# A binarised convolution's first pair of images in two row parts, with filler products ahead of it

## The chip, the cores and the metric

The kernel runs on the eight cores of one Trainium2 chip, the same program on each. Every core gets all 32 images, its own four first, computes the convolution block for the whole batch (batch normalisation needs the statistics of all images), and then attention and experts for its own four. Nothing is exchanged between cores. The metric is the device time of the slowest core, in microseconds (us), as the median of several runs.

## What is computed

`x` is 32 images of 128 channels and 28 x 28 points, in float32. Cut to what matters:

```python
out = conv3x3(binarize(x), binarize(w1))          # binarize: +1 where >= 0, else -1
out = clip(batchnorm(out, gamma1, beta1), -1, 1)  # over all 32 images
out = conv3x3(binarize(out), binarize(w2)) + x
x = clip(batchnorm(out, gamma2, beta2), -1, 1)
t = tokens of x                                   # 784 tokens of 128 channels per image
t = t + banded_attention(layernorm(t))
t = t + top2_of_8_experts(layernorm(t))
```

The change lies at the very start: the first pair of images and the first convolution.

## The kernel before

**Two images per pass.** The 32 images are 16 pairs. VectorE packs a pair into one float16 image: the sign of the first as plus or minus about 1, and that of the second as 0 or 2047, so that one pass of matmuls convolves both and the two results are taken apart by rounding. `sign_pair(g)` waits for pair g's load and makes the two bit images (lines 949 and 950), `pack(c, g)` adds them into the middle of a 30 x 30 padded image, one of a ring of three (line 959).

**The first convolution.** `conv(0, g)` runs 18 matmuls on TensorE (line 1319): nine taps for the upper 14 rows of the result, then nine for the lower 14, each with 392 columns, into one of four PSUM bank pairs (`psA`, `psW`, `psF`, `psX`). The upper 14 rows need the upper 15 rows of the image, the lower 14 need the rest too. ScalarE then rounds (line 732), keeps the second image (738) and sums squares (742); VectorE decodes the first image (`low_image`, line 965) and takes statistics (977).

**The start of each queue.** SP issues the first convolution's weights (line 561), pairs 0 to 7 (line 558), the second convolution's weights, pairs 8 to 15, and the rest, all in one queue. TensorE first multiplies a buffer of zeros, `squares`, 12 times into a PSUM bank that is not read (`warm_up`, line 1292), then turns the binarised first weights with nine transposes (`turn_weights`, line 1304), which ScalarE copies to SBUF (lines 725 and 726), and then waits for the packed pair 0 and for these weights. VectorE clears `squares` (984), makes the signs of the weights (944), and then `sign_pair` and `pack` for pairs 0 and 1 before it enters the loop of pairs.

**After it.** When the 16 pairs are through, TensorE turns the second weights (line 1304 again) and multiplies unused data while the statistics are finished; then come the second convolution and, by a hand-made list of steps, attention and experts. In that list the steps `keep_warm` are further unused products (line 1292).

Of the kernel before, what the change touches and what calls it, by code (L numbers as in the profile page):

```python
# [24 lines left out]
ALU = mybir.AluOpType  # L25
# [7 lines left out]
P = 128  # L33
CORES = 8
IMAGES, SIDE = 32, 28
T = SIDE * SIDE
# [4 lines left out]
PAIRS = IMAGES // 2  # L41
LAST = PAIRS - 1
LATE_W2 = 8

WARM_UP = (12, 22, 20, 12)
GAP_1, GAP_2 = (26, 10), 9

LOW_SUMMED = range(1, LAST - 2, 2)
# [3 lines left out]
HIGH = 2047.0  # L52
CENTRE = (HIGH + 1.0) / 2.0
# [31 lines left out]
POOL_ADDS = (2,5)  # L85
SPREAD_RING = 3
PIECES = 2
SPLIT_T1 = (2, 3, 4, 5, 6, 7)
SPLIT_RING = 2
SPLIT_DOWN = ((2, 1), (2, 4), (2, 6), (3, 1), (3, 4), (3, 6), (4, 1), (4, 4), (4, 6), (5, 1), (5, 4), (5, 6), (6, 1), (6,  # L90
# [123 lines left out]
def build(nc, x, w1, w2, gamma1, beta1, gamma2, beta2, Wt, Wx, bh, Wa, ba, router_w,  # L214
          fw1, fb1, fw2, fb2, out):
    x_d = x.rearrange("n c h w -> c n (h w)")
    out_d = out.rearrange("n c h w -> c n (h w)")

    with ExitStack() as ctx:
# [3 lines left out]
        def ps(name, shape, dt=F32):  # L223
            return ctx.enter_context(nc.psum_tensor(name, shape, dt))

        def sem(name):
            return ctx.enter_context(nc.semaphore(name))
# [61 lines left out]
        xres, at = shared(arena, 0, [P, IMAGES, T])  # L289
        conv1, at = shared(arena, at, [P, IMAGES, T], F16)  # L290
        pads, at = shared(arena, at, [P, PAD_RING, PAD * PAD], F16)
        bits, at = shared(arena, at, [P, 2, 2 * T], F16)
        rounded, at = shared(arena, at, [P, 2, T])
        squares, at = shared(arena, at, [P, T], BF16)
# [66 lines left out]
        psX = ps("psX", [P, 2, 512])  # L361
# [9 lines left out]
        s_pool = sem("pool_const_step")  # L371
        s_dve = sem("dve_step")
        s_zeros = sem("zeros_ready")
        s_bits = sem("bits_ready")
        s_cwbin = sem("conv_w_binarised")
        s_cwT = sem("conv_w_transposed")
        s_cwok = sem("conv_w_ready")
        s_rowsT = sem("rows_transposed")
        s_x = [sem(f"x_pair{g}_loaded") for g in range(PAIRS)]
        s_padok = sem("pad_ready")  # L380
        s_conv = sem("conv_done")
        s_rounded = sem("high_rounded")
# [70 lines left out]
        def img(pad):  # L453
            return pad.rearrange("p (r c) -> p r c", c=PAD)

        def rows_of(v):
            return v.rearrange("p (r c) -> p r c", c=SIDE)
# [97 lines left out]
        @block.sync  # L555
        def _(sp):
            def load_x(g):
                sp.dma_start(xres[:, 2 * g:2 * g + 2, :], x_d[:, 2 * g:2 * g + 2, :]).then_inc(s_x[g], 16)

            for c, w in enumerate((w1, w2)):  # L560
                sp.dma_start(cw_raw[c], w.rearrange("o i a b -> o (i a b)")).then_inc(s_cw[c], 16)
# [4 lines left out]
            n = 0  # L566
# [357 lines left out]
        def _(dve):  # L924
            v_ = nc.vector
# [20 lines left out]
            def sign_pair(g):  # L946

                dve.wait_ge(s_x[g], 16)
                v_.tensor_scalar(bits[:, g % 2, 0:T], xres[:, 2 * g, :], 0.0, CENTRE, ALU.is_ge, ALU.subtract)
                v_.tensor_scalar(bits[:, g % 2, T:], xres[:, 2 * g + 1, :], 0.0, HIGH, ALU.is_ge,  # L950
                                 ALU.mult).then_inc(s_bits, 1)

            def pack(c, g):

                dve.wait_ge(s_bits, c * PAIRS + (c + 1) * (g + 1))
                n = c * PAIRS + g
                if n >= PAD_RING:
                    dve.wait_ge(s_conv, 2 * (n - PAD_RING + 1))
                v_.tensor_tensor(img(pads[:, n % PAD_RING, :])[:, 1:1 + SIDE, 1:1 + SIDE], rows_of(bits[:, g % 2, 0:T]),  # L959
                                 rows_of(bits[:, g % 2, T:]), ALU.add).then_inc(s_padok, 1)  # L960
# [23 lines left out]
            v_.memset(squares, 0.0).then_inc(s_zeros, 1)  # L984
            sign_w(0)
            dve.wait_ge(s_pool, POOL_PADS)
            for g in range(2):
                sign_pair(g)
                pack(0, g)
            for g in range(LAST):  # L990
                if g == LATE_W2 + 2:
                    sign_w(1)
# [59 lines left out]

            def place_high(g):

                dve.wait_ge(s_bits, PAIRS + 2 * g + 1)
                v_.tensor_scalar(bits[:, g % 2, T:], bits[:, g % 2, T:], HIGH, CENTRE, ALU.mult,
                                 ALU.subtract).then_inc(s_bits, 1)

# [226 lines left out]
        def _(pe):  # L1285
# [3 lines left out]
            def warm_up(passes, bank, weights, rows_):  # L1289

                for _ in range(passes):
                    mm(bank[:, 0:HALF], weights, rows_[:, 0:HALF], start=True, stop=True)

            pe.wait_ge(s_zeros, 1)
            warm_up(WARM_UP[0], psX[:, 0, :], squares[:, 0:P], squares)
            pe.wait_ge(s_pool, POOL_IDENT)
# [3 lines left out]
            def turn_weights(c, bank):  # L1300
                pe.wait_ge(s_cwbin, c + 1)
                for k in range(TAPS):
                    dst = bank[:, k // 8, :].bitcast(BF16)[:, (k % 8) * P:(k % 8 + 1) * P]
                    ins = tr(dst, by_tap[:, k, :], ident_bf[:, :])
                ins.then_inc(s_cwT, 1)

            turn_weights(0, psW)
            pe.wait_ge(s_cwok, 1)

            def conv(c, g):  # L1310

                n = c * PAIRS + g
                pe.wait_ge(s_padok, n + 1)
                if g >= SLOTS_A:
                    pe.wait_ge(s_resid[0] if c else s_low, 2 * (g - SLOTS_A + 1))
                dst, pad = conv_ps[g % SLOTS_A], img(pads[:, n % PAD_RING, :])
                for b in range(2):
                    for k in range(TAPS):
                        ins = mm(dst[:, b, 0:HALF], cw[:, c, k * P:(k + 1) * P],  # L1319
                                 pad[:, b * ROWS + k // 3:b * ROWS + k // 3 + ROWS, k % 3:k % 3 + SIDE],  # L1320
                                 start=(k == 0), stop=(k == TAPS - 1))
                    ins.then_inc(s_conv, 1)
# [235 lines left out]
```

## Time and profile before

| what | us |
|---|---|
| median of 3 runs (lowest, highest) | 290.41 (289.76, 290.54) |
| the profiled execution | 290.32 |
| its longest span, core 6 | 288.6 |
| spans of all cores | 286.0 to 288.6 |
| busy on core 6: TensorE, VectorE, ScalarE, GpSimd | 261.4, 242.6, 212.1, 57.4 |

A span goes from a core's first to its last instruction. Busy time adds up what an engine's instructions took. In the rows, PE is TensorE, DVE is VectorE, ACT is ScalarE, SPq is the queue in which SP issues its DMAs, and L1319 is line 1319 of the kernel before. `x18` behind a row means that 18 instructions in a row are merged; the row's time then runs from the first start to the last end, and since matmuls are pipelined, neighbouring rows can overlap by a little. Most buffers lie in one SBUF tensor and carry its name, `arena`.

### The profile page before, as it was taken

The numbers are of one execution on the slowest core, as the hardware profiler recorded it, in microseconds if no ns is written. First come the engines' busy times: TensorE is split into PE (matmuls) and PEld (weight loads), VectorE is DVE, ScalarE is ACT, GpSimd is POOL, SyncE is SP. The second block draws the span as 40 slices with busy tenths as digits, with TensorE's granted clock in tenths as the row PEclk, the third lists the DMA queues.
The fourth block names the chain that finished last, engine by engine and source line by source line (L and its number), as shares of the span: only waits on it lengthen the run. The fifth ranks groups of instructions, "written<-read, shape, count | busy, mean of one in ns | idle before, by whom it ended". The sixth has DMA issues, their size and how long they took to land.

```text
span 288.6 us, 5082 instructions; the slowest of 8 cores (286.0 to 288.6 us)
## 1 busy us (share of the span) xinstructions
PE 261.4 (91%) x1671; PEld 152.6 (53%) x1671; DVE 242.6 (84%) x597; ACT 212.1 (73%) x396; POOL 57.4 (20%) x72
## 2 busy tenths in 40 slices
PE   6499999998999999987887687889999999999995
PEld 2255555564555555544652243465665657666552
DVE  1448999997799999966899899788879889897884
ACT  1139999895279999998689589779775757856852
POOL 8200000003200000001756368131052110103000
PEclk9999999999999999999999979999999999999999
DMA  6999999100000000000000000071616344541670
GB/s 160 294 330 324 324 318 319 33 0 2 0 0 5 0 0 2 0 0 5 0 3 0 0 2 0 2 217 20 215 16 239 94 160 150 185 172 26 231 279 28
DMA packets 11786, 30.00 MB, mean 104 GB/s; under 512 B 2184, under 2 KB 5360, under 8 KB 11760
## 3 DMA queue, kind: packets, MB, share of 16 engines
q1 hardware_dynamic: 11760, 29.69, 31.8%
q8 instruction: 13, 0.21, 0.3%
q14 instruction: 13, 0.11, 0.1%
HBM read 27.98 MB, written 1.71 MB: 103 GB/s over the span
## 4 chain that ended last, share of the span: by engine, by line
PE 59%; DVE 12%; ACT 11%; DMA 8%; issue 6%; POOL 3%; DVEq 0%; SPq 0%; ACTq 0%; POOLq 0%
PE psA L1319 10%; PE psX L1527 8%; PE psF L1319 6%; PE psW L1319 6%; PE psX L1319 6%; DMA arena<-token_weights 4%; ACT arena L845 3%; DMA arena<-in_x_dram 3%; ACT arena L742 2%; PE psA L1453 2%; PE psA L1502 1%; PE psF L1418 1%; DVE arena L525 1%; PE psX L1502 1%; PE psX L1504 1%
## 5 line engine op out<-in xcount | busy, mean ns | idle before, releaser
L742 ACT ACTIVATE arena<-arena 128x784 bf16<-128x784 f32 (+1 forms) x52 | 44.0, 847 | 0.4
L1527 PE MATMUL psX<-arena,w2f 128*128 128x392 f32 x92 | 37.4, 504 | 0.2 <-DVE arena L1268 0.2
L1268 DVE TENSOR_TENSOR arena<-arena 128x392 f32<-128x392 f32 x64 | 34.4, 566 | 2.5 <-issue 0.8
L1319 PE MATMUL psA<-arena 128*128 128x392 f16 x144 | 28.4, 355 | 5.6 <-DVE arena L959 5.6
L738 ACT ACTIVATE arena<-arena 128x784 f16<-128x784 f32 (+1 forms) x34 | 27.5, 810 | 0.4
L845 ACT ACTIVATE arena<-arena,bh 128x1568 f32<-128x1568 f32 x16 | 24.6, 1594 | 1.7 <-DVE arena L525 1.7
L1319 PE MATMUL psX<-arena 128*128 128x392 f16 x144 | 25.8, 332 | 0.1
L1319 PE MATMUL psW<-arena 128*128 128x392 f16 x144 | 25.8, 332 | 0.0
L1319 PE MATMUL psF<-arena 128*128 128x392 f16 x144 | 25.8, 332 | 0.0
L663 POOL TENSOR_TENSOR bnv<-bnv,neg_half 128x1 f32<-128x1 f32 x2 | 1.2, 576 | 118.7 <-DVE bnv L1026 118.7
L1319 PEld LDWEIGHTS psA<-arena 128*128 128x128 f16 x144 | 14.6, 103 | 18.2 <-issue 8.9
L917 ACT ACTIVATE arena<-psA,rwT 128x392 f32<-128x392 f32 x32 | 18.7, 583 | 3.2 <-DVE arena L1268 1.6
L917 ACT ACTIVATE arena<-psX,rwT 128x392 f32<-128x392 f32 x32 | 18.6, 582 | 2.5 <-PE psX L1504 2.5
L713 POOL TENSOR_TENSOR arena<-arena,neg_half 98x4 f32<-98x4 f32 x8 | 9.3, 1159 | 54.3 <-DVE arena L1207 54.2
L1319 PEld LDWEIGHTS psX<-arena 128*128 128x128 f16 x144 | 13.9, 97 | 10.8 <-DVE arena L959 0.5
L1319 PEld LDWEIGHTS psW<-arena 128*128 128x128 f16 x144 | 14.0, 97 | 10.5 <-issue 0.2
L1319 PEld LDWEIGHTS psF<-arena 128*128 128x128 f16 x144 | 14.0, 97 | 10.4
L732 ACT ACTIVATE arena<-psA 128x784 f32<-128x784 f32 x8 | 6.6, 826 | 17.5 <-PE psA L1319 17.0
L1527 PEld LDWEIGHTS psX<-arena,w2f 128*128 128x128 f32 x92 | 15.8, 190 | 6.2 <-issue 1.2
L959 DVE TENSOR_TENSOR arena<-arena 128x784 f16<-128x784 f16 x32 | 18.3, 572 | 0.6
L1063 DVE SCALAR_TENSOR_TENSOR arena<-arena 128x784 f32<-128x784 f32 x16 | 15.5, 969 | 1.0 <-ACT arena L732 1.0
L1418 PE MATMUL psF<-arena,wa 128*32 128x392 f32 x128 | 13.8, 509 | 2.6 <-ACT arena L845 2.6
(220 smaller groups left out, 603.9 us busy)
## 6 DMA issues: line engine op xcount, KB each, us to landing
arena<-in_x_dram SPq DMA_DIRECT2D x16, 784.0 KB, 18.9
arena<-token_weights SPq DMA_DIRECT2D x16, 784.0 KB, 7.4
out_dram<-arena SPq DMA_DIRECT2D x8, 196.0 KB, 8.1
arena<-in_L_conv_w_dram SPq DMA_DIRECT2D x2, 576.0 KB, 13.1
w1f<-in_L_ffn_w_dram SPq DMA_DIRECT2D x1, 512.0 KB, 17.2
w2f<-in_L_ffn_w_dram SPq DMA_DIRECT2D x1, 512.0 KB, 17.5
token_weights<-arena SPq DMA_DIRECT2D x8, 12.2 KB
bh<-in_L_attn_bh_dram SPq DMA_DIRECT2D x4, 0.1 KB
```

The lines of the kernel that those rows point to most:

```text
L713: g_.tensor_tensor(rstd2[:, n % 2, :], lvar2[:, n % 2, :], neg_half[0:TOK, 0:LT], ALU.pow).then_inc(s_rstd2, 1)
L732: a_.activation(halves_of(rounded[:, g % 2, :])[:, h0:h1], conv_ps[g % SLOTS_A][:, h0:h1, 0:HALF], ACT.Copy, scale=1.0 / HIGH, bias=ROUND_ ...
L738: a_.activation(halves_of(conv1[:, 2 * g + 1, :])[:, h0:h1], halves_of(rounded[:, g % 2, :])[:, h0:h1], ACT.Copy, bias=-ROUND_EVEN, accum_ ...
L742: return a_.activation(squares, v, ACT.Square, accum_out=sums[:, 1, n:n + 1])
L845: a_.activation(v, v, ACT.Tanh, bias=bh4[:, 0:1]).then_inc(s_tanh, 1)
L917: a_.activation(hidden[:, v % HIDDEN_RING, :], up[v % 2][:, 0:HALF], ACT.Gelu, bias=rwT[:, 1, j:j + 1], scale=1.0 / W_SCALE).then_inc(s_ge ...
L959: v_.tensor_tensor(img(pads[:, n % PAD_RING, :])[:, 1:1 + SIDE, 1:1 + SIDE], rows_of(bits[:, g % 2, 0:T]), rows_of(bits[:, g % 2, T:]), AL ...
L1063: v_.scalar_tensor_tensor(xres[:, n, :], rounded[:, g % 2, :], ROUND_EVEN, xres[:, n, :], ALU.subtract, ALU.add, accum_out=sums[:, 0, at:a ...
L1268: v_.tensor_tensor(weighed[:, v % WEIGHED_RING, :], hidden[:, v % HIDDEN_RING, :], spread[:, b % SPREAD_RING, j * HALF:(j + 1) * HALF], AL ...
L1319: ins = mm(dst[:, b, 0:HALF], cw[:, c, k * P:(k + 1) * P], pad[:, b * ROWS + k // 3:b * ROWS + k // 3 + ROWS, k % 3:k % 3 + SIDE], start=( ...
L1418: ins = mm(psF[COLS * c:COLS * (c + 1), 0, 0:HALF], w_, h[:, (BLOCKS * b + j) % RING, at_:at_ + HALF], start=(j == 0), stop=(j == BLOCKS - 1))
L1527: mm(acc[:, 0:HALF], w2f[:, j, :], weighed[:, v % WEIGHED_RING, :], start=False, stop=(j == EXPERTS - 1)).then_inc(s_down, 1)
```

## The change

The load of pair 0 is cut into two DMAs: the upper 15 rows (`TOP` = 420 of 784 points) of both images with a semaphore of their own, `s_xtop`, then the lower 13 rows. VectorE makes signs and packs for the upper rows, then for the lower ones, and then goes on with pair 1. `conv(0, 0)` waits for the upper rows only (`s_padtop`) and, ahead of its tenth matmul, for the lower ones. Between the turning of the first weights and pair 0, TensorE runs ten more products of `squares` (`START_WARM`). Since pair 0 no longer counts in `s_bits`, the counts waited for in `pack` and `place_high` are one lower.

```diff
+START_WARM = 10
+TOP = (SIDE // 2 + 1) * SIDE
...
-        s_bits = sem("bits_ready")
+        s_bits, s_part = sem("bits_ready"), sem("first_pair_bits_ready")
+        s_xtop, s_padtop = sem("x_top_rows_loaded"), sem("pad_top_rows_ready")
...
             def load_x(g):
-                sp.dma_start(xres[:, 2 * g:2 * g + 2, :], x_d[:, 2 * g:2 * g + 2, :]).then_inc(s_x[g], 16)
+                if g == 0:
+                    sp.dma_start(xres[:, 0:2, 0:TOP], x_d[:, 0:2, 0:TOP]).then_inc(s_xtop, 16)
+                    sp.dma_start(xres[:, 0:2, TOP:], x_d[:, 0:2, TOP:]).then_inc(s_x[g], 16)
+                else:
+                    sp.dma_start(xres[:, 2 * g:2 * g + 2, :], x_d[:, 2 * g:2 * g + 2, :]).then_inc(s_x[g], 16)
...
             def pack(c, g):
-                dve.wait_ge(s_bits, c * PAIRS + (c + 1) * (g + 1))
+                dve.wait_ge(s_bits, c * PAIRS + (c + 1) * (g + 1) - 1)
...
-            for g in range(2):
-                sign_pair(g)
-                pack(0, g)
+            for rows_, ready in (((0, TOP), s_xtop), ((TOP, T), s_x[0])):
+                dve.wait_ge(ready, 16)
+                t0, t1 = rows_
+                v_.tensor_scalar(bits[:, 0, t0:t1], xres[:, 0, t0:t1], 0.0, CENTRE, ALU.is_ge, ALU.subtract)
+                v_.tensor_scalar(bits[:, 0, T + t0:T + t1], xres[:, 1, t0:t1], 0.0, HIGH, ALU.is_ge,
+                                 ALU.mult).then_inc(s_part, 1)
+                dve.wait_ge(s_part, 2 if t0 else 1)
+                v_.tensor_tensor(img(pads[:, 0, :])[:, 1 + t0 // SIDE:1 + t1 // SIDE, 1:1 + SIDE], rows_of(bits[:, 0, t0:t1]),
+                                 rows_of(bits[:, 0, T + t0:T + t1]), ALU.add).then_inc(s_padok if t0 else s_padtop, 1)
+            sign_pair(1)
+            pack(0, 1)
...
             def place_high(g):
-                dve.wait_ge(s_bits, PAIRS + 2 * g + 1)
+                dve.wait_ge(s_bits, PAIRS + 2 * g)
...
             turn_weights(0, psW)
+            warm_up(START_WARM, psX[:, 0, :], squares[:, 0:P], squares)
             pe.wait_ge(s_cwok, 1)
             def conv(c, g):
                 n = c * PAIRS + g
-                pe.wait_ge(s_padok, n + 1)
+                if n == 0:
+                    pe.wait_ge(s_padtop, 1)
+                else:
+                    pe.wait_ge(s_padok, n + 1)
...
                 for b in range(2):
+                    if n == 0 and b == 1:
+                        pe.wait_ge(s_padok, 1)
```

TensorE at the start of the program, with the semaphores that each row waits for. Before:

```order
L1292 MATMUL psX<-arena 128x392 [waits zeros_ready]
L1292 MATMUL psX<-arena 128x392 x11
L1304 MATMUL psW<-ident_bf,arena 128x128 [waits conv_w_binarised,pool_const_step]
L1304 MATMUL psW<-ident_bf,arena 128x128 x8
L1319 MATMUL psA<-arena 128x392 [waits pad_ready,conv_w_ready]
L1319 MATMUL psA<-arena 128x392 x17
L1319 MATMUL psW<-arena 128x392 [waits pad_ready]
```

And in the changed kernel, whose line 1307 is the old 1292, 1319 the old 1304 and 1340 the old 1319:

```order
L1307 MATMUL psX<-arena 128x392 [waits zeros_ready]
L1307 MATMUL psX<-arena 128x392 x11
L1319 MATMUL psW<-ident_bf,arena 128x128 [waits conv_w_binarised,pool_const_step]
L1319 MATMUL psW<-ident_bf,arena 128x128 x8
L1307 MATMUL psX<-arena 128x392 x10
L1340 MATMUL psA<-arena 128x392 [waits pad_top_rows_ready,conv_w_ready]
L1340 MATMUL psA<-arena 128x392 x8
L1340 MATMUL psA<-arena 128x392 [waits pad_ready]
L1340 MATMUL psA<-arena 128x392 x8
L1340 MATMUL psW<-arena 128x392 [waits pad_ready]
```

The ten products stand between the transposes and pair 0 and wait for nothing; pair 0 (psA) has its wait moved to the upper rows and a second one in its middle.

VectorE at the start. Before:

```order
L944 TENSOR_SCALAR arena<-arena 128x1152 [waits conv_w1_loaded]
L949 TENSOR_SCALAR arena<-arena 128x784 [waits x_pair0_loaded,pool_const_step]
L950 TENSOR_SCALAR arena<-arena 128x784
L959 TENSOR_TENSOR arena<-arena 128x28x28 [waits bits_ready]
L949 TENSOR_SCALAR arena<-arena 128x784 [waits x_pair1_loaded]
```

And in the changed kernel:

```order
L951 TENSOR_SCALAR arena<-arena 128x1152 [waits conv_w1_loaded]
L997 TENSOR_SCALAR arena<-arena 128x420 [waits x_top_rows_loaded,pool_const_step]
L998 TENSOR_SCALAR arena<-arena 128x420
L1001 TENSOR_TENSOR arena<-arena 128x15x28 [waits first_pair_bits_ready]
L997 TENSOR_SCALAR arena<-arena 128x364 [waits x_pair0_loaded]
L998 TENSOR_SCALAR arena<-arena 128x364
L1001 TENSOR_TENSOR arena<-arena 128x13x28 [waits first_pair_bits_ready]
L956 TENSOR_SCALAR arena<-arena 128x784 [waits x_pair1_loaded]
```

Three operations over 784 points have become six over 420 and 364, all ahead of pair 1.

## Rows read from the trace of the kernel before

**Rows 1.** The cores: span, and mean granted TensorE clock

```profile
core 0: 288.0 us, clock 0.994
core 1: 286.0 us, clock 0.982
...
core 6: 288.6 us, clock 0.994
```

**Rows 2.** Core 6 in order of time: start us, us, engine line op

```profile
1.25 7.01 SPq L558 DMA_DIRECT2D arena<-in_x_dram  x8
...
1.40 4.10 PE L1292 MATMUL psX<-arena 128*128 128x392 bf16 x12 [1.40 <-DVE arena L984]
...
6.01 0.76 DVE L944 TENSOR_SCALAR arena<-arena 128x1152 bf16<-128x1152 f32 x1 [4.67 <-DMA arena<-in_L_conv_w_dram]
...
6.91 1.15 PE L1304 MATMUL psW<-ident_bf,arena 128*128 128x128 bf16 x9 [1.41 <-POOL centre L631]
...
8.10 1.02 ACT L725 ACTIVATE arena<-psW 128x1024 f16<-128x1024 bf16 x1 [6.01 <-PE psW L1304]
...
10.21 0.57 DVE L949 TENSOR_SCALAR arena<-arena 128x784 f16<-128x784 f32 x1 [3.44 <-DMA arena<-in_x_dram]
...
12.00 5.81 PE L1319 MATMUL psA<-arena 128*128 128x392 f16 x18 [3.94 <-DVE arena L959]
...
12.39 0.57 DVE L949 TENSOR_SCALAR arena<-arena 128x784 f16<-128x784 f32 x1 [0.53 <-DMA arena<-in_x_dram]
...
13.46 0.57 DVE L959 TENSOR_TENSOR arena<-arena 128x784 f16<-128x784 f16 x1
...
17.65 3.22 PE L1319 MATMUL psW<-arena 128*128 128x392 f16 x18
...
20.71 3.22 PE L1319 MATMUL psF<-arena 128*128 128x392 f16 x18
```

**Rows 3.** Busy time by stretch: cores 6 (three rows) and 1; clock third from last

```profile
12.00:14.00 2.00, 2.00 (x7) 0.91 (x8) 1.58 (x3) 0.00 (x0) 0.00 (x0) 1.00 1.03 295
...
71.00:72.60 1.60, 0.15 (x2) 0.09 (x2) 1.53 (x4) 0.00 (x0) 1.44 (x3) 1.00 0.00 0
...
168.00:171.00 3.00, 3.00 (x13) 1.20 (x15) 3.00 (x4) 2.13 (x2) 1.91 (x2) 0.50 0.00 0
...
12.00:14.00 2.00, 2.00 (x8) 0.87 (x7) 1.64 (x4) 0.00 (x0) 0.00 (x0) 0.50 1.00 329
```

**Rows 4.** In order of time: core 0 (four rows), then core 5 (three)

```profile
7.05 1.15 PE L1304 MATMUL psW<-ident_bf,arena 128*128 128x128 bf16 x9 [1.55 <-POOL centre L631]
...
11.15 5.81 PE L1319 MATMUL psA<-arena 128*128 128x392 f16 x18 [2.96 <-DVE arena L959]
...
13.55 0.57 DVE L959 TENSOR_TENSOR arena<-arena 128x784 f16<-128x784 f16 x1
...
16.80 3.22 PE L1319 MATMUL psW<-arena 128*128 128x392 f16 x18
...
6.11 0.73 PE L1304 MATMUL psW<-ident_bf,arena 128*128 128x128 bf16 x9 [1.16 <-POOL neg_half L629]
...
10.61 5.06 PE L1319 MATMUL psA<-arena 128*128 128x392 f16 x18 [3.77 <-DVE arena L959]
...
15.50 3.22 PE L1319 MATMUL psW<-arena 128*128 128x392 f16 x18
```

**Rows 5.** Second weights turned: core 1 (two rows), then core 6

```profile
15.70 3.22 PE L1319 MATMUL psW<-arena 128*128 128x392 f16 x18
...
61.89 0.70 PE L1304 MATMUL psA<-ident_bf,arena 128*128 128x128 bf16 x9
...
63.84 0.70 PE L1304 MATMUL psA<-ident_bf,arena 128*128 128x128 bf16 x9
```

**Rows 6.** DMA queue of core 6 in 47 to 49 and 10 to 40: packets, MB, share

```profile
q1 hardware_dynamic: 875, 0.61, 97.6%
...
q1 hardware_dynamic: 3181, 9.55, 98.4%
```

## The prediction, made before the changed kernel ran

> **What bounds the kernel now.** I read the list of cores first. The time is that of the slowest core, core 6 with 288.6 us; core 0 is right behind it, core 1 ends 2.6 us sooner [rows 1]. The profiled execution took 290.32 us, 1.7 us more than the longest span, and its time lies 0.1 us under the median of the runs shown. Next I read the start of core 6 in order of time [rows 2]. TensorE multiplies zeros until 5.50, turns the first weights from 6.91 to 8.06, and then stands still until 12.00, waiting for pair 0: the load of its images (landed at 10.2) and three VectorE operations (from 10.21 on). Then pair 0 takes from 12.00 to 17.65, 5.65 us, while pair 1, with the same 18 matmuls, takes 3.06 (17.65 to 20.71). That is 0.327 us per matmul, the pace of the 12 zero products ((4.10 - 0.5)/11), against 0.170: half the clock against the whole. The granted-clock column hides this on core 6, where it says 1.00 while seven matmuls start in 2 us; core 1, with eight in the same 2 us, says 0.50 [rows 3]. So TensorE is at 1.2 GHz there, and at 2.4 GHz afterwards.
>
> How long the half clock lasts comes from the same rows. With n slow matmuls, 0.327n + 0.170(18 - n) is pair 0's time: core 6 and core 0 (11.15 to 16.80) give n = 16.5, or 5.4 us of slow work; core 5 (10.61 to 15.50) gives 11.7, or 3.8 us [rows 2, 4]. So the rise came 3.8 to 5.4 us after the run of real matmuls had begun.
>
> Does time gained there reach the end? Cores are a ready experiment. Core 6 starts pair 1 at 17.65 and turns the second weights at 63.84; core 1 does so at 15.70 and 61.89 [rows 2, 5]: 46.19 us on both. From pair 1 to the end it is 271.0 on core 6, 271.2 on core 0 and 270.3 on core 1 [rows 1, 2, 4, 5]. The whole rest shifts rigidly with the start of pair 1, to within 0.9 us.
>
> **The change part by part.**
>
> *Ten zero products.* They stand behind the turning of the weights, so on core 6 from 8.06; 10 x 0.327 = 3.27 us, until about 11.35 at half clock (1.7 us in all at full clock). ScalarE's copy of the weights into SBUF, for which pair 0 waits too, follows 8.10 and took 1.02 plus a small piece [rows 2]; it hides behind them. They are in front of pair 0 on the same engine, so they hold it back if its upper rows are ready earlier. Their gain is that TensorE's run now begins at 8.06, not 12.00: by the 3.8 to 5.4 us above, the clock rises at 11.9 to 13.5.
>
> *The load in two parts.* The upper 15 of 28 rows land between the first weights (6.0) and the whole pair (10.2); by bytes at 6.0 + 4.2 x 420/784 = 8.25. There are 256 more packets, 16 on each of 16 engines. By the bandwidth rows, 875 packets of 0.7 KB took 0.976 x 16 x 2 us, 36 ns each; 3181 packets of 3.0 KB took 148 ns [rows 6]. The line through both leaves almost nothing per packet, so the price lies between 0 and a whole small packet, 16 x 36 ns = 0.57 us; I take 0.1, near the line. The extra issue on SP costs nothing: its queue had eight loads issued by 8.26, when the first pair had not landed [rows 2].
>
> *VectorE.* A sign operation takes 0.57 us for 784 elements, 0.76 for 1152 [rows 2], so 0.16 + 0.52 per thousand: 0.38 for 420, 0.35 for 364. Three for the upper rows come to 1.15 us, so these are ready at 9.4 to 9.5. The lower rows land at 10.3 and are packed by 11.4. Queued behind them are pair 1's signs, which waited for their load until 12.39 [rows 2]: covered by 1 us. Without that cover the added 0.5 us would go to pair 1. The new wait inside pair 0, nine matmuls in, comes at 12.9 at the earliest, 1.5 us after the lower rows are there; zero.
>
> *The sum on core 6.* Pair 0 begins at about 11.37, not 12.00. Rise at 11.9: 1.6 slow matmuls and 16.4 fast, pair 1 at 14.7. Rise at 13.5: 6.5 slow, 11.5 fast, 15.45. Middle 15.1, so 2.55 us earlier. *On core 0* the weights are turned at 8.20, zeros end at 11.5, rise at 12.0 to 13.6, pair 1 at 14.8 to 15.55 instead of 16.80: 1.6 us earlier in the middle. Core 6 then ends at 286.05, core 0 at 286.4, and core 0 sets the time: 286.4 + 1.7 = **288.1 us**. The floor is pair 1's own rows: packed at 14.03 on core 6 and 14.12 on core 0 [rows 2, 4], plus 0.13.
>
> Where the stall goes: TensorE then runs into pair 1's rows with about 1 us to spare, and behind that the old rhythm (TensorE back to back at 3.06 per pair) begins.
>
> *A rule that speaks against the split.* Two pairs landed 2.2 us apart (VectorE's first reads at 10.21 and 12.39) [rows 2], which is 803 KB at 365 GB/s; no start-up shows between transfers queued behind each other. The Trainium skill, DMA: Bandwidth & Descriptors, section Anatomy of one DMA, states a fixed cost of about 2 us per DMA beside the bytes (fitted on GpSimd's path); were it paid in full by the extra piece, the result would be 289.3 instead of 288.1.
>
> **The rivals.**
>
> *Clock full before pair 0.* If the zeros alone bring the clock up, pair 0 takes 3.06 from 11 or so, and pair 1's rows become the bound: 14.25 on core 0, 2.55 earlier, 285.45 + 1.7 = 287.2. For it: core 5's short slow stretch. Against: zeros last 3.3 us, under the 3.8.
>
> *The extra transfer pays a start of its own.* The first load, issued at 0.81, landed at 6.0: 5.2 us for 0.59 MB, of which 1.8 at the later 320 GB/s; so 3.4 us of start [rows 2, 6]. If the second piece delayed everything behind it by about 2 us, pair 1's rows on core 0 would be packed at 16.1, pair 1 at 16.25: 0.55 earlier, 289.2; with the full 3.4 it would be 17.6, and the time 290.8. The spacing of 2.2 us speaks against it.
>
> *The change doesn't do it.* If zeros don't count and the clock rises only after pair 0 as before, pair 0 takes 5.65 from 11.5 on core 0: 17.15, 0.35 later than now, since the zeros hold it back; core 6 gains 0.65. That is 288.35 + 1.7 = 290.1, no change. Against: core 5 turned the weights in 0.73 us, core 6 in 1.15 [rows 2, 4], so on core 5 the first zeros had brought the clock up.
>
> *Slower: the clock falls again at pauses.* The clock has fallen once after the start: 168 to 171 at 0.50 [rows 3]; (1 - 0.994) x 288.6/0.5 = 3.5 us on core 6. TensorE pauses from 71.0 to 72.6 (busy for 0.15 of 1.60) with no fall [rows 3]. Work that comes there at another time might meet a fall; each fall costs about half of that, 1.7 us, where TensorE binds. Two more give 288.1 + 3.4 = 291.5, slower; one gives 289.8; it turns the result from two on. Against: cores that begin pair 1 at 15.70, 16.80 and 17.65 run the same length from there to within 0.9 us, less than one fall. The old fall may also move off; on core 6 it lies mostly over keep_warm products, which nobody reads, so I count that as zero.
>
> **How the numbers follow.** Forecast 288.1 (287.5 to 288.7): 0.67. Pair 1's rows bind, 287.2: 0.13. Start of the extra transfer, 289.2: 0.06. Clock not brought forward, 290.1, or one more fall, 289.8: 0.10. Two falls or the whole 3.4 us, 290.8 to 291.5: 0.04. A change under 0.3% (0.87 us) can't be told from none here. So faster 0.86, same 0.11, slower 0.03 (of the last 0.04, the part above 291.3). The range 287.1 to 289.2 leaves out the last two cases and takes in the packets' 0.57.
>
> **What would show it.** Pair 0's 18 matmuls on cores 0 and 6 should start near 11.4 and span 3.3 to 4.1 us instead of 5.65; pair 1 at 14.7 to 15.6; the second weights turned 46.2 later. If pair 0 begins near 9.5, the zeros ran fast; if pair 1 starts at VectorE's pack plus 0.13, its rows bind. Pair 1's first sign later than about 12.6 on core 6 would show the transfer's price, and more stretches at 0.50 would show falls. I am wrong if pair 1 comes earlier and the span doesn't.

## The result: 1.8 us faster, 0.7 us less than forecast

| | before | changed | ratio, 95% interval |
|---|---|---|---|
| median | 290.60 us (18 runs) | 288.77 us (18 runs) | 0.9936, 0.9918 to 0.9954 |
| profiled execution | 290.32 us | 288.84 us | |
| longest span in it | 288.6 us (core 6) | 286.8 us (core 1) | |
| time around that span | 1.72 us | 2.04 us | |

The forecast was 288.1 us, in a range of 287.1 to 289.2. In this text medians of the time are over all runs; ratios, their intervals and medians over cores leave out the runs in a slower state, in which a whole die shows a lower granted clock. The list of cores of the changed kernel answers to [rows 1]:

```profile
core 0: 283.7 us, clock 0.993
core 1: 286.8 us, clock 0.994
...
core 4: 286.1 us, clock 1.000
core 5: 283.4 us, clock 1.000
```

Four cores (0, 2, 5, 6) end at 283.4 to 283.7, four (1, 3, 4, 7) at 285.9 to 286.8: of every two neighbours (0 and 1, 2 and 3, ...) one is early and one late. It was so before, with 286.0 to 286.7 and 288.0 to 288.6. Which of two neighbours is late changes from execution to execution; in nearly all of them it is the one whose first weights land later. So the early cores have gained 2.7 us and the late ones, which set the time, 2.0. Much of the rest of this text hangs on that split.

**A late core.** Core 4 of the changed kernel in order of time (start, duration, engine, line, operation; answers to [rows 2]; L1307 are the zeros, L1319 the turning of weights, L1340 the convolution):

```profile
6.80 0.76 DVE L951 TENSOR_SCALAR arena<-arena 128x1152 bf16<-128x1152 f32 x1 [5.46 <-DMA arena<-in_L_conv_w_dram]
...
7.71 1.15 PE L1319 MATMUL psW<-ident_bf,arena 128*128 128x128 bf16 x9 [2.21 <-POOL band L642]
...
8.65 3.47 PE L1307 MATMUL psX<-arena 128*128 128x392 bf16 x10
8.71 0.38 DVE L1001 TENSOR_TENSOR arena<-arena 128x420 f16<-128x420 f16 x1
...
9.81 0.27 ACT L733 ACTIVATE arena<-psW 128x128 f16<-128x128 bf16 x1
...
11.92 4.09 PE L1340 MATMUL psA<-arena 128*128 128x392 f16 x18
...
13.75 0.57 DVE L966 TENSOR_TENSOR arena<-arena 128x784 f16<-128x784 f16 x1
...
15.84 3.22 PE L1340 MATMUL psW<-arena 128*128 128x392 f16 x18
...
62.03 0.70 PE L1319 MATMUL psA<-ident_bf,arena 128*128 128x128 bf16 x9
```

The ten zeros take 3.27 us (8.65 to 11.92), so they run at half clock, and the upper rows, packed at 9.09, wait 2.8 us. Of that the zeros account for about 1.8, as ScalarE's copy of the weights, for which pair 0 waits too, ends only at 10.08. Pair 0 then takes 3.92 us until 15.84; 0.327n + 0.170(18 - n) = 3.92 gives 5.5 slow matmuls, so the clock rises near 13.7, 5.05 us after the zeros began. Pair 1's rows were packed at 14.32 and wait for TensorE. The second weights are turned 46.19 us after pair 1 began, as before.

**An early core.** Core 0, the same way:

```profile
5.45 1.13 PE L1319 MATMUL psW<-ident_bf,arena 128*128 128x128 bf16 x9
6.39 1.85 PE L1307 MATMUL psX<-arena 128*128 128x392 bf16 x10
8.39 1.69 PE L1340 MATMUL psA<-arena 128*128 128x392 f16 x9
10.63 1.70 PE L1340 MATMUL psA<-arena 128*128 128x392 f16 x9 [0.55 <-DVE arena L1001]
13.46 3.23 PE L1340 MATMUL psW<-arena 128*128 128x392 f16 x18 [1.12 <-DVE arena L966]
```

Here the first weights land before the opening twelve zeros end, TensorE has no pause from 1.40 to the end of the ten zeros, and these take 1.85 us: the clock is at 2.4 GHz almost from their start. Pair 0 needs 1.69 and 1.70 us for its halves, and TensorE waits for VectorE's pack of pair 1 (12.82 to 13.39). Six of the eight cores (0, 2, 3, 5, 6, 7) begin pair 1 within 0.1 us of that pack's end: its rows bind there. Only cores 1 and 4 are still held by pair 0.

**The clock after a pause.** Core 1 is the third kind. Busy time by stretch, the granted clock third from last (answers to [rows 3]):

```profile
8.00:10.00 2.00, 2.00 (x16) 1.36 (x17) 1.25 (x3) 1.19 (x2) 1.37 (x7) 0.80 0.93 287
10.00:12.00 2.00, 2.00 (x8) 0.89 (x7) 0.96 (x3) 0.00 (x0) 0.27 (x2) 0.50 0.97 303
12.00:14.00 2.00, 2.00 (x12) 1.07 (x10) 1.19 (x3) 0.00 (x0) 0.00 (x0) 0.85 1.00 307
14.00:16.00 2.00, 2.00 (x14) 1.13 (x13) 0.99 (x3) 0.81 (x1) 0.00 (x0) 1.00 0.97 323
```

TensorE stood still from 5.50 to 7.97 and then worked without a break. It turned the weights in 0.74 us and did its first zeros at full clock, fell to half in the middle of the zeros, after work had resumed, and was back at full near 12.6 (pair 0 took 3.75 us, so 4.4 slow matmuls from 11.17). I read it as a late effect of the pause; no run here shows that by itself. Pair 1 begins at 14.92.

**The last stage.** Core 1 began pair 1 at 14.92, 0.9 us before core 4, and yet ends 0.7 us after it: from pair 1 to the end it needs 271.88 us, core 4 270.26. Where a core loses time can be read between the small stores of token weights, one in each of the eight chains of attention and experts. Core 1's sixth and eighth store are long. SyncE's queue on core 1 shows the store (L592) and the two loads behind it that spread them over the partitions (L598), which wait for the store (start, duration, queue, line):

```profile
242.94 0.28 SPq L592 DMA_DIRECT2D token_weights<-arena  x1
245.32 0.79 SPq L598 DMA_DIRECT2D arena<-token_weights  x2
...
267.15 0.29 SPq L592 DMA_DIRECT2D token_weights<-arena  x1
269.17 1.02 SPq L598 DMA_DIRECT2D arena<-token_weights  x2
```

And on core 4:

```profile
243.41 0.28 SPq L592 DMA_DIRECT2D token_weights<-arena  x1
244.83 0.80 SPq L598 DMA_DIRECT2D arena<-token_weights  x2
...
267.61 0.28 SPq L592 DMA_DIRECT2D token_weights<-arena  x1
268.99 1.03 SPq L598 DMA_DIRECT2D arena<-token_weights  x2
```

From store to load it is 2.38 and 2.02 us on core 1, 1.42 and 1.38 on core 4. (The first chain's takes 1.7 on both, the five others' 1.4 to 1.5.) The long sixth store costs nothing: from the sixth store to the eighth it is 24.21 us on core 1 and 24.20 on core 4. From the eighth store to the end it is 19.6 against 18.4 us; that is 1.2 of the 1.6 us, and the rest was lost before the sixth. The chain that ended last on core 1 runs through the eighth store and the load behind it, and VectorE then waits 1.39 us, until the loaded weights are there:

```profile
267.15 2.01 DMA token_weights<-arena
269.17 5.81 DMA arena<-token_weights
274.98 1.39 issue
276.85 0.56 DVE arena L1283
```

**The old fall of the clock** (168 to 171 in [rows 3]) is still there on cores 0, 2, 6 and 7, and gone on 1, 3, 4 and 5. One stretch, core 0 and then core 1:

```profile
164.00:167.00 3.00, 3.00 (x12) 1.08 (x14) 3.00 (x4) 2.29 (x2) 1.92 (x2) 0.52 0.00 0
```

```profile
164.00:167.00 3.00, 2.56 (x16) 1.48 (x16) 3.00 (x2) 2.32 (x3) 2.92 (x1) 1.00 0.00 0
```

Its absence is worth 0.5 us: the matmuls with the value weights begin 154.0 us after pair 1 where it falls, 153.4 to 153.5 where it doesn't. On the early cores 0.3 of it is left at the end: from pair 1 on it is 270.0 us on core 5 and 270.2 to 270.3 on 0, 2 and 6.

### The profile page after: what moved, and what is told of

It is laid out like the page before. It is cut to its first block, busy times and chain, and to the rows that moved or that the text cites. A ratio compares the mean times of both kernels' runs of the same rounds, so it can differ in the third digit from the quotient of the medians.

```text
span 286.8 us, 5106 instructions; the slowest of 8 cores (283.4 to 286.8 us)
## 1 busy us (share of the span) xinstructions
PE 260.3 (91%) x1681; PEld 152.5 (53%) x1681; DVE 243.3 (85%) x600; ACT 212.1 (74%) x396; POOL 57.5 (20%) x72
## 4 chain that ended last, share of the span: by engine, by line
PE 55%; DVE 13%; ACT 11%; DMA 8%; issue 7%; POOL 4%; DVEq 0%; ACTq 0%; POOLq 0%
PE psA L1340 9%; PE psX L1548 7%; PE psF L1340 6%; PE psW L1340 6%; DMA arena<-token_weights 6%; PE psX L1340 6%; ACT arena L852 4%; DVE arena L528 2%; ACT arena L749 2%; PE psA L1474 2%; DMA token_weights<-arena 2%; PE psF L1439 1%; PE psA L1523 1%; POOL arena L528 1%; PE psX L1523 1%
## 5 line engine op out<-in xcount | busy, mean ns | idle before, releaser
L1340 PE MATMUL psA<-arena 128*128 128x392 f16 x144 | 26.5, 338 | 1.6 <-DVE arena L966 1.6
L1340 PE MATMUL psX<-arena 128*128 128x392 f16 x144 | 25.8, 333 | 0.1
L1340 PE MATMUL psW<-arena 128*128 128x392 f16 x144 | 25.8, 332 | 0.0
L1340 PE MATMUL psF<-arena 128*128 128x392 f16 x144 | 25.8, 332 | 0.0
L1340 PEld LDWEIGHTS psA<-arena 128*128 128x128 f16 x144 | 14.2, 99 | 13.2 <-issue 2.9
L1340 PEld LDWEIGHTS psX<-arena 128*128 128x128 f16 x144 | 13.9, 97 | 10.7 <-DVE arena L966 0.5
L1340 PEld LDWEIGHTS psW<-arena 128*128 128x128 f16 x144 | 14.0, 97 | 10.4
L1340 PEld LDWEIGHTS psF<-arena 128*128 128x128 f16 x144 | 14.0, 97 | 10.4
L739 ACT ACTIVATE arena<-psA 128x784 f32<-128x784 f32 x8 | 6.6, 826 | 14.1 <-PE psA L1340 13.7
```

The costliest lines, as they stand in the source:

```text
L1340: ins = mm(dst[:, b, 0:HALF], cw[:, c, k * P:(k + 1) * P], pad[:, b * ROWS + k // 3:b * ROWS + k // 3 + ROWS, k % 3:k % 3 + SIDE], start=( ...
```

## Experiments

Twelve experiments ran; the two of experiment 8 stand there and not in the table. Each ratio is to runs of the kernel before that ran beside it; their medians were 290.56 to 290.71 us, and 291.39 beside the two light spreads of the table. The last two columns give what tells the kernels apart best: the medians, over the runs of a kernel and its four couples of neighbours, of the span of the earlier and of the later core.

| kernel | median us (runs) | ratio to before, 95% interval | earlier, later core | difference |
|---|---|---|---|---|
| before (runs beside the first four) | 290.63 (34) | | 285.95, 288.2 | 2.3 |
| changed | 288.77 (18) | 0.9936, 0.9918 to 0.9954 | 283.5, 286.1 | 2.6 |
| zeros alone | 289.69 (12) | 0.9951, 0.9917 to 0.9985 | 284.1, 287.0 | 2.9 |
| row parts alone | 288.99 (12) | 0.9942, 0.9906 to 0.9978 | 283.75, 286.15 | 2.85 |
| four zeros | 289.01 (12) | 0.9959, 0.9925 to 0.9992 | 283.6, 285.9 | 2.3 |
| two pairs in parts, ten zeros | 288.39 (11) | 0.9930, 0.9894 to 0.9966 | 283.25, 285.9 | 2.8 |
| two pairs, four zeros | 288.06 (12) | 0.9899, 0.9866 to 0.9932 | 283.3, 285.6 | 2.3 |
| the same again | 288.08 (10) | 0.9912, 0.9875 to 0.9950 | 283.2, 285.5 | 2.3 |
| two pairs, no zeros | 288.30 (9) | 0.9912, 0.9882 to 0.9941 | 283.35, 285.9 | 2.5 |
| changed, again | 289.05 (12) | 0.9939, 0.9905 to 0.9972 | 283.6, 286.35 | 2.8 |
| changed, light spread | 287.83 (7) | 0.9861, 0.9808 to 0.9915 | 283.55, 285.05 | 1.35 |
| before, light spread | 289.54 (12) | 0.9914, 0.9884 to 0.9945 | 285.95, 287.2 | 1.2 |

**1. The zeros alone.** The kernel before, with the ten zeros:

```diff
+START_WARM = 10
             turn_weights(0, psW)
+            warm_up(START_WARM, psX[:, 0, :], squares[:, 0:P], squares)
             pe.wait_ge(s_cwok, 1)
```

> The kernel before with the ten zero products alone; pair 0 is loaded and packed whole. Theory A (the gain is the clock: TensorE's run starts at the zeros): pair 0 still starts near 12.0 on the late core of a pair, but takes 3.1 to 4.0 us instead of 5.65, so pair 1 starts 1.7 to 2.4 us earlier and the time falls to 0.992 to 0.995 of before. Theory B (the gain is the earlier upper rows): at most 0.6 us, 0.998 or more.

It came to 289.69 us, 0.9 faster than before by the medians and 1.4 by the ratio, 0.9951, just above theory A's range. Core 3, a late one, as the clearest case:

```profile
7.76 1.15 PE L1305 MATMUL psW<-ident_bf,arena 128*128 128x128 bf16 x9 [2.26 <-POOL band L636]
8.70 2.84 PE L1293 MATMUL psX<-arena 128*128 128x392 bf16 x10
12.34 3.22 PE L1321 MATMUL psA<-arena 128*128 128x392 f16 x18 [0.79 <-DVE arena L960]
15.39 3.22 PE L1321 MATMUL psW<-arena 128*128 128x392 f16 x18
```

Pair 0 begins no earlier than before (12.34) and takes 3.05 us instead of 5.65. So zeros do bring the clock up: on six of the eight cores pair 0 runs wholly at full clock. Core 4 is the exception: its zeros ended at 7.9, TensorE waited 3.28 us for the images, and pair 0 took 4.68, as the clock had fallen.

**2. The row parts alone.** The changed kernel with `START_WARM = 0`.

> The changed kernel without the ten zero products: pair 0 in two row parts only. Theory A, by which any matmuls bring the clock up, useful ones as well: pair 0 starts at 9.5 to 10.2 on the late cores, 3.8 to 5.4 us of it slow, pair 1 at 14.4 to 15.6, about as with the zeros: 0.992 to 0.995. Rival (the zeros are what counts): pair 0 takes the whole 5.65 us from about 10, pair 1 at 15.7 or later, a gain of 1.5 us or less, 0.995 or more.

It came to 288.99 us, which can't be told from the changed kernel. A late core, 5:

```profile
7.04 0.73 PE L1319 MATMUL psW<-ident_bf,arena 128*128 128x128 bf16 x9 [1.72 <-POOL centre L638]
9.96 5.75 PE L1340 MATMUL psA<-arena 128*128 128x392 f16 x18 [2.18 <-DVE arena L1001]
15.54 3.22 PE L1340 MATMUL psW<-arena 128*128 128x392 f16 x18
```

Pair 0 begins 2 us sooner than with the zeros on core 4, runs 5.58 us almost all at half clock (16 of 18 matmuls), and pair 1 begins at 15.54 instead of 15.84. The two parts buy the same thing on a late core: the slow stretch lasted 5.2 us here from the start of pair 0 (16 x 0.327) and 5.05 us on core 4 of the changed kernel from the start of the zeros, spent on real work or on zeros. In the time, both together can't be told from the row parts alone.

**3. Four zeros** instead of ten, which fill only the wait (`START_WARM = 4`).

> The changed kernel with 4 zero products instead of 10. On late cores the ten hold pair 0 back after its upper rows are packed (in the changed kernel's trace core 4 had them at 9.1 and began pair 0 at 11.92). Theory A: the clock rises at the same time, and slow time spent on zeros is spent on pair 0, so late cores begin pair 1 about 0.5 to 1 us earlier: 0.990 to 0.993. Rival (pair 1's own rows bind everywhere): the same as the changed kernel, 0.9936.

The start went as expected: pair 1 began at 15.01 on the latest core, 0.8 us before the changed kernel's latest. The time did not follow: 289.01 us. The second weights were turned at 61.20 at the latest, yet cores 1, 2 and 4 needed 271.6 to 272.7 us from pair 1 on. On the late cores the gain was lost after the convolutions. This miss led to the last two experiments.

**4. Two pairs in row parts.** As pair 1's rows bind on most cores, it is loaded and packed in two parts too; the ten zeros stay.

```diff
-                if g == 0:
+                if g < 2:
...
-            for rows_, ready in (((0, TOP), s_xtop), ((TOP, T), s_x[0])):
+            for k in range(4):
+                g, low = k // 2, k % 2
...
-                if n == 0:
-                    pe.wait_ge(s_padtop, 1)
+                if n < 2:
+                    pe.wait_ge(s_padtop, n + 1)
```

> The changed kernel with pair 1 loaded and packed in two row parts too. In the changed kernel six of eight cores began pair 1 within 0.1 us of its pack. If pair 1's rows bind: those cores begin pair 1 0.5 to 0.9 us earlier, the time falls by 0.2 to 0.6 us against the changed kernel, 0.9915 to 0.993. If the cores that bind are those whose pair 0 is late: no change, 0.9936. If more, smaller transfers cost time: 0.995 or more.

It came to 288.39 us. Pair 1's upper rows begin at 11.4 to 14.2, and the next rows bind: on core 6 the fourth pair's, with waits that were not there before.

```profile
13.52 3.22 PE L1340 MATMUL psW<-arena 128*128 128x392 f16 x18
16.76 3.23 PE L1340 MATMUL psF<-arena 128*128 128x392 f16 x18
20.63 3.23 PE L1340 MATMUL psX<-arena 128*128 128x392 f16 x18 [0.64 <-DVE arena L967]
24.01 1.19 PE L1340 MATMUL psA<-arena 128*128 128x392 f16 x6 [0.15 <-DVE arena L967]
```

So on the cores bound by rows part of pair 1's earlier start is given back at the next pairs, 0.9 to 1.5 us of it: the second weights come 47.1 to 47.7 us after pair 1 instead of 46.2. The early cores turn them at 59.13 to 59.34, against 59.45 to 59.66.

**5. Two pairs and four zeros.**

> Both pairs in two row parts, and four zero products instead of ten. If slow zeros hold pair 0 back on late cores and pair 1's rows bind elsewhere, both are relieved: late cores begin pair 1 at 13 to 14, and the time is 0.990 to 0.992. If the next rows in line (pairs 2 and 3) or the transfers at the end take it back, as the longer rests with two pairs in parts hint: 0.993, as with ten zeros.

288.06 us, and 288.08 when it ran again: 2.5 to 2.9 us faster than before by the medians and the ratios, the best of all that compute the whole.

**6. The same again, and without zeros,** side by side.

> Both pairs in two row parts with four zero products, unchanged, beside the one without zeros. Theory: 288.06 us as before, pair 1 on the latest core no later than 14.5, ratio to the kernel before 0.990 (2.5 to 2.9 us faster), and 0.5 to 0.8 us faster than without zeros. Rival (its 288.06 was a lucky set of executions): it comes back to the 288.4 to 288.8 of the kernel with ten zeros.

> Both pairs in two row parts, no zero products ahead of pair 0. Theory (zeros bring the clock up where pair 0 comes late): on the cores whose first weights come late, pair 0 begins at 9.0 to 9.9 us and runs 4.5 to 5.7 us, mostly at half clock, as it did with one split pair and no zeros; pair 1 then begins at about 15.0 on the latest core, against 14.4 with four zeros, so the second weights are turned 0.5 to 0.8 us later and the time is 288.6 to 288.9. Rival (with both pairs split the zeros do nothing): pair 1 on the latest core and the time stay within 0.3 us of the kernel with four zeros.

The time came back, but not for the reason I gave. On core 5 of the kernel with four zeros the clock was at full for the turning (0.73 us) and at half when pair 0 came (0.61 in the mean of 8 to 10, 0.50 from 10 on):

```profile
7.27 0.73 PE L1319 MATMUL psW<-ident_bf,arena 128*128 128x128 bf16 x9 [1.94 <-POOL band L641]
7.84 0.93 PE L1307 MATMUL psX<-arena 128*128 128x392 bf16 x4
10.09 5.69 PE L1340 MATMUL psA<-arena 128*128 128x392 f16 x18 [1.31 <-DVE arena L1003]
15.62 3.22 PE L1340 MATMUL psW<-arena 128*128 128x392 f16 x18
```

Pair 1 began at 15.62, not by 14.5. Without zeros the latest was 15.40, and the time 288.30, 0.2 us away. The rival holds: with both pairs in parts the zeros can't be seen in the time. And a late core may begin pair 1 at 14.4 or at 15.6 without moving the time.

**7. The changed kernel again,** beside kernels with a lighter last stage.

> The changed kernel once more, on the chip of these runs, to set the others against: 0.9936, within 0.992 to 0.9955; pair 1 at 13.0 to 13.6 on the early cores and 14.2 to 15.8 on the late ones.

289.05 us, ratio 0.9939: the result repeats. Its slowest core is 2, which began pair 1 at 13.95, and not 5, which began at 16.09. Core 2 lost its lead in the last stage.

**8. A lighter spread of token weights, in the last five chains.** Each half of the spread loads one expert's weights of four.

```diff
                     e0, e1 = EXPERTS // PIECES * k, EXPERTS // PIECES * (k + 1)
+                    e1 = e1 if n < SPREAD_RING else e0 + 1
```

> The kernel before, with a quarter of the spreading of token weights for the last five of eight chains (one expert in four is loaded, the other weights stay those of an older chain, so the result is not the reference's). Theory: the rest of the program after pair 1 is longer on some cores (271 to 272 us instead of 270) because these transfers land late there; then all cores should need 270.0 to 270.4 from pair 1 on, and the time falls by 0.5 to 1 us, 0.9965 to 0.998. Rival (the rest varies for another reason): the spread of 270 to 272 stays.

> The changed kernel with the same edit of the transfers (again not the reference's result). Theory: with the late transfers gone the whole gain at pair 1 reaches the time: 2.0 to 2.6 us below the kernel before with the same edit, where the changed kernel gained 1.85. That is about 0.988 to 0.990 of the kernel before. Rival (some of the gain is lost between pair 1 and attention): 0.991 or more, with longer rests on cores that began pair 1 early.

289.91 us on the kernel before (ratio 0.9965, 0.9921 to 1.0010) and 288.40 on the changed one (6 runs; 0.9896, 0.9844 to 0.9948): too wide to tell the theories apart by time. The trace of the second says more. The long stores in the sixth and eighth chain are gone on all eight cores (1.38 to 1.48 us). Core 7 lost 2.5 us in the first chains instead, where the spread was still whole. So the edit had to reach all chains. Core 5 showed a price of the change that I come back to: TensorE waited 2.39 us for pair 1's rows, the clock fell, and pair 1 took 4.70 us instead of 3.06.

**9. The light spread in all eight chains,** on both kernels.

```diff
+                    e1 = e0 + 1
...
-                                     spread[:, b % SPREAD_RING, j * HALF:(j + 1) * HALF], ALU.mult)
+                                     spread[:, b % SPREAD_RING, j // 4 * 4 * HALF:(j // 4 * 4 + 1) * HALF], ALU.mult)
```

> The changed kernel with the spread of token weights made light in all eight chains: each half of it loads the weights of one expert in four, and VectorE weighs all four with them, so this kernel leaves the other experts' weights out. Theory (in the last stage the later core of a pair loses time where its small store of token weights and the loads behind it meet the other core's loads, the more the closer the two run): every small store takes its usual 1.4 to 1.5 us on all cores, and from the turning of the second weights to the end the later cores need 223.7 to 224.4 us like the earlier ones, however close they run; in the changed kernel they needed 224.1 to 225.7. The latest core turns the second weights at about 62.0, so the longest span is 286.1 and the time 287.8 to 288.1. Rival (the late cores' loss has another cause, such as the clock or the granting of VectorE's ports): the later cores still need up to 225.7 and the time stays at 288.6 to 289.0.

> The kernel before with the same light spread in all eight chains, so that the other experts' weights are left out here too. Theory: the later cores need 223.7 to 224.4 us from the turning of the second weights to the end instead of 224.7 to 225.1; the longest span is 63.8 + 224.2 = 288.0 and the time 289.7, so the light spread gives back 0.6 to 0.9 us here, and the light changed kernel is 1.6 to 2.0 us faster than this one, ratio 0.9935: the whole shift of the latest core's start reaches the end. Rival (the tail loses nothing to the loads): 290.4 to 290.7 as with the full spread.

287.83 and 289.54 us, both times in the theory's range or within 0.2 us of it. (What the light spread takes off the kernel before, 1.85 us against the runs beside it, is more than the theory's 0.6 to 0.9.) On all 16 cores the time from the turning of the second weights to the end is 223.7 to 224.2 us, and the sixth and eighth stores take 1.38 to 1.48. (Of all stores only the first chain's was longer, up to 2.1 us in the changed kernel, against the theory's word, and no one waits for it long: those cores' rest is the same.) The later core ends 1.2 to 1.35 us after its neighbour in the median, where it was 2.2 to 2.9 in every kernel with the whole spread; the earlier cores end when they did before. What the later core loses in the last stage is due to the token-weight transfers.

How much it loses depends on how close it follows. I took the 40 couples of neighbours from the ten profiles with the whole spread (all but that of experiment 8). The lag is the difference of their turnings of the second weights; the extra is what the sixth and eighth store of the later core took over 1.40 (even cores) or 1.48 us (odd cores), summed; the rest runs from that turning to the end. Means:

| lag, us | couples | extra of two stores | rest, later core | rest, earlier core |
|---|---|---|---|---|
| under 1.0 | 11 | 1.81 | 225.85 | 224.01 |
| 1.0 to 1.5 | 11 | 1.35 | 225.20 | 224.04 |
| 1.5 to 2.0 | 11 | 0.70 | 224.63 | 223.99 |
| over 2.0 | 7 | 0.14 | 224.25 | 223.87 |
| light spread, 0.5 to 3.2 | 8 | -0.02 | 224.05 | 223.99 |

The extra is a mark that a late core's transfers are slowed, and not itself the loss: from the sixth store to the eighth all 40 later cores take 24.2 to 24.3 us, however long the sixth store is. Against the median of the earlier cores a later core loses 1.1 us in the mean, 0.5 of it behind the eighth store and 0.3 between the fourth and the fifth. There the load is late behind a store of the usual length. The clearest case is core 6 of experiment 1, with a lag of 0.33, both stores at 1.4 and a rest of 227.4. In its fourth chain the loads were issued 1.40 us after the store, and VectorE waited 2.50 us (L592 are the loads here, L1269 the weighing); the trace puts the landing of the first load at 232.25, 9.2 us after its issue, where the same load of its neighbour took 5.0:

```profile
223.04 0.80 SPq L592 DMA_DIRECT2D arena<-token_weights  x2
...
232.33 1.04 DVE L1269 TENSOR_TENSOR arena<-arena 128x392 f32<-128x392 f32 x2 [2.50 <-issue]
```

A later core that catches up with its neighbour by 1 us, from a lag of 2 on down, gets about 1 us more in the last stage. In the ten profiles it ends 1.6 to 3.7 us after its neighbour, 2.5 in the mean, at any lag from 0.13 to 2.86. That it is the neighbour's loads that it meets, and not its own, is argued from this dependence; a kernel in which only one of the two has light loads was not tried.

## Why the prediction was near, and where it failed

The profile after makes its own sum: pair 1 at 14.92 on core 1, 271.88 to the end, 2.04 around the span, 288.84. The forecast had 15.2, 271.2 and 1.7. So pair 1 came 0.28 sooner than forecast, the rest was 0.68 longer, and the time around the span 0.34 longer. That the sum came near is in part luck: the early start and the long rest stood on a core that the forecast did not have in view, and they partly cancel.

Over all runs it is much the same. The median of the longest span went from 288.75 us in the kernel before (runs beside the first four experiments) to 286.75, where the forecast had 286.4, and the time around it from 1.74 to 2.05, where the forecast kept 1.7. So of the 0.7 us that the forecast lacks, about half lies outside the spans.

- **The bound and the clock: right.** Pair 0 ran at half clock for want of an earlier run; the zeros took 0.327 us each where the clock was low, and it rose 5.05 us after they began on core 4, inside the 3.8 to 5.4 read from the kernel before. The zeros alone (experiment 1) show it by itself. But the row parts alone (experiment 2) give the same time as the whole change: the gain comes from a run of TensorE that begins sooner, and the zeros are not needed for it.
- **"The first weights (6.0)": mis-sized.** I took core 6's arrival for all. VectorE begins their signs at 5.79 to 6.98 on the four late cores; in experiment 1, whose loads are those of before, at 6.19 to 7.24, so it is scatter and not the new transfer. On core 4 that put the zeros, pair 0 and pair 1 later, 15.84 where I had at most 15.55, and in the second profile it is 16.09 on core 5.
- **"With about 1 us to spare" before pair 1's rows: wrong on six cores.** I held the clock at full before pair 0 to be a rival with 0.13, since the zeros last 3.3 us and the rise had come 3.8 us or more after a run began. But the run doesn't begin with them: on core 0 TensorE had worked since 1.40. The rival's picture came true on the early cores, mine on the late ones, and its 287.2 did not come, as the late cores set the time.
- **The transfer in two parts: near.** VectorE packs pair 1 from 13.87 in the mean of the late cores, 13.56 before; 12.69 against 12.55 on the early ones. That is 0.1 to 0.3 us, against my 0.1 and the bound of 0.57. On core 4 the first signs of the upper rows, the lower rows and pair 1 stand at 8.01, 9.71 and 12.67. The Trainium skill, DMA: Bandwidth & Descriptors, section Anatomy of one DMA, states a fixed cost of about 2 us per DMA; paid in full by the extra piece it would, as an estimate, have put pair 1's signs about 2 us later, and between transfers that are queued behind each other no run here shows that. The 289.3 us that the prediction worked out from it is 0.5 from the 288.77, a little nearer than my 288.1, but by luck: what brought the time up was something else.
- **VectorE and the waits: right.** The upper rows take 1.08 us (8.01 to 9.09), the lower ones are packed before pair 0 needs them wherever the zeros ran at half clock, in whole or in part; on core 0 TensorE waits 0.55 us for them, at full clock and with pair 1's rows not yet there.
- **"46.19 us" to the second weights: right,** 46.2 on six cores and 46.4 on two.
- **"The whole rest shifts rigidly, to within 0.9 us": the step that failed.** It is 270.0 to 272.0 us in the changed kernel and up to 272.95 in its second profile. I had read 270.3 against 271.2 in the kernel before as scatter. It was the token-weight transfers: the late cores 0, 2, 4 and 6 had stores of 1.8 to 2.45 us there already. By the medians the light spread takes 1.1 us off the kernel before (290.6 to 289.5) and 0.9 off the changed one (288.8 to 287.8); by the ratios, whose runs of before came to 291.4 in that set, 2.5 and 2.2. Either way the transfers cost both kernels about the same: with the light spread the change is worth 1.7 us, no more than the 1.8 with the whole one. So they settle which core comes last and break the rigid rest, but they don't account for the missing 0.7 us. What I missed is that their price moves with a core's start. With the whole spread a late core's own head start was mostly paid back, and I read the end as set by its neighbour's start.
- **A fall of the clock, at 1.7 us each: the price right, the place new.** None hit the changed kernel's two profiles. In the light ones one core each (of 16) waited 2 us for pair 1's rows and fell. Core 2 of experiment 9, busy time by stretch:

```profile
12.00:14.00 2.00, 0.01 (x1) 0.01 (x1) 1.62 (x3) 1.76 (x3) 0.00 (x0) 1.00 1.01 300
14.00:16.00 2.00, 2.00 (x9) 1.04 (x10) 1.42 (x3) 0.00 (x0) 0.00 (x0) 0.72 1.00 323
16.00:18.00 2.00, 2.00 (x7) 0.90 (x6) 2.00 (x4) 0.00 (x0) 0.00 (x0) 0.50 0.97 321
```

Pair 1 took 4.71 us there (13.99 to 18.70), 1.65 more than usual, and this core set that execution's time. The old fall, which I counted as zero if it moved off, did move off on four cores and gave 0.5 us.

This reading also orders the other kernels. Four kernels, or runs of them, with pair 0 alone in parts have medians of 288.77 to 289.05; their early cores turn the second weights at 59.6 to 59.9 in the mean. The four with both pairs in parts have 288.06 to 288.39; there it is 59.1 to 59.3. How early the latest core starts orders neither group. The intervals of the best of each overlap (0.9866 to 0.9932 and 0.9918 to 0.9954), so the 0.7 us between the groups rests on the four medians of each lying apart. About 0.25 us of it lies outside the spans.

**Open:** why one of two neighbours gets its first weights 1 to 2 us late; and what the 0.3 us around the span are. They are no scatter: the median of the time less the longest span is 2.02 to 2.08 us in each of the six kernels, or runs of them, with pair 0 alone in parts, 1.72 to 1.75 in those with no pair in parts, zeros or not, and 1.78 to 1.80 with both pairs in parts. So they go with the kernel and not with the execution; what they are, no run shows.

## What to carry to other kernels

Before you carry a head start to the end, look for a late stage in which cores share something, and compare cores by their distance there, not by their own length: a core that catches up with its neighbour may only arrive sooner at the same queue. Here idle-time matmuls that lift the clock were worth what they filled and no more: behind the point where real rows were ready they only replaced slow real work, and a split that moved work forward bought the same. And when a wait is filled or a start moved, ask at once which pause TensorE will have next, as the clock may fall there. And compare the time outside the spans between kernels, too.

## What was not expected of the hardware

- Of two neighbouring cores one gets its first 576 KB by 4.4 to 5.4 us (VectorE's first reading) and the other by 5.4 to 7.2 in most profiles, and which of the two it is changes.
- On core 1 of the changed kernel the clock fell after work had resumed, not in the pause: TensorE paused from 5.50 to 7.97, turned the weights at full clock (0.74 us) and went to half only in the midst of the zeros. A stretch whose column says 1.00 is no proof of the full clock either: core 4's says 1.00 from 10 to 12, where eight matmuls start in 2 us.
- A store of 12 KB to memory takes 1.4 us with the light spread and up to 2.8 us (3.3 and 4.3 once each) with the whole one, in the chains where, as argued above, a neighbour's loads of 784 KB run. (From its issue to that of the load that waits for it; the first chain's store is longer with either.)
